# Gram products two chunks ahead, q's products kept in PSUM, and the leaf product on VectorE

## The edit

The Gram products of chunk m+2 are made near the end of chunk m, in another PSUM bank (`bank_t`); before they were those of chunk m+1 at the start of chunk m. The cross products move to the end of the chunk before. The SyncE queue issues `gram` before q's spreads, loads `grams` one chunk later than the rest, and waits for it and for `kqd` ahead of q's spreads. q's products stay in the PSUM bank that they come from, and `tmpq` and `tmps` go. The leaf product moves from GpSimd to VectorE, after `fours` and ahead of `z_init`. GpSimd's product beta k moves into the middle of `prepare`.

```diff
 # SyncE, grams_of(r, c, m, turns)
                 if turns is not None:
                     sp.wait_ge(leaf_in[1 - c], turns * 32)
                     sp.wait_ge(gram_in[1 - c], turns * 32)
-                    sp.wait_ge(gq_in[1 - c], turns * 32)
-                    sp.wait_ge(kqd_in[1 - c], turns * 32)
...
                 sp.dma_start(leafm[c][:], flat(leaf_dram, 0, (0, P), (1, LM))).then_inc(leaf_in[c], 32)
+                sp.wait_ge(gram_spread.sem, gram_spread.at(r, 16 * GRAM_PARTS))
+                if m is not None:
+                    sp.wait_ge(c_mm.sem, c_mm.at(m + 1, 0))
+                sp.dma_start(gram[c][:, 0:4 * P], flat(g8_dram, 0, (4 * P, P), (1, 4 * P))).then_inc(gram_in[c], 16)
...
+                if turns is not None:
+                    load_grams(1 - c, m)
+                    sp.wait_ge(gq_in[1 - c], turns * 32)
+                    sp.wait_ge(kqd_in[1 - c], turns * 32)
                 for i, k in ((2, 4), (1, 2)):
                     diagonal(gq_dram, i * 2 * GP, 0, k, 1, 2 * P, 2 * k * (ROW + 1), H * CH // (2 * k), gq_spread)
...
-                        grams_of(n * 2 + c + 1, 1 - c, n * 2 + c, n + 1)
+                        grams_of(n * 2 + c + 2, c, n * 2 + c, n + 1 + c)
 # GpSimd
-                leaf_matrix(m + 1, 1 - c, n + c)
...
+                prepare(m + 1, 1 - c, n + c, (2 * b + c + 1) % 4, next_beta_k)
 # TensorE, chunk
-                    pe.wait_ge(in_done[rc], (n + c) * 16 + 16)
-                    pe.wait_ge(x_cp.sem, x_cp.at(m, 0))
-                    pe.wait_ge(cs_used.sem, cs_used.at(m, 0))
-                    gram_heads(r, rc)
-                    cross_heads(m, c)
                     pe.wait_ge(z_ready.sem, z_ready.at(m, 2))
...
                     fours_turn(m)
+                    pe.wait_ge(in_done[c], n * 16 + 32)
+                    gram_heads(m + 2, c)
                     z_state(r, rc)
                     small_sum(m, rc if b or c or q is not None else 0, 1)
+                    pe.wait_ge(gs_cp.sem, gs_cp.at(m + 2, 1))
                     level_turn(m, 4, uc, 4)
                     pe.wait_ge(ut_cp.sem, ut_cp.at(m, 4))
                     z_cross()
                     experts(q, b, c, 3)
+                    pe.wait_ge(q_step.sem, q_step.at(m, 3))
+                    cross_heads(m + 1, rc)
 # ScalarE, chunk
                 turned_fours(m)
+                gram_copy(m + 2)
                 z_copy(m, c)
                 turned(m, 4, 4 * P)
                 experts(q, b, c, 3)
+                cross_copy(m + 1)
 # VectorE
+            def leaf_matrix(r, c, turn):
+                dve.wait_ge(decay_ready.sem, decay_ready.at(r, 1))
+                dve.wait_ge(leaf_in[c], turn * 32 + 32)
+                mul(leafm[c][:], leafm[c][:], decay[:]).then_inc(leaf_ready.sem, 1)
...
-                mul(blocks(tmps[:, 256:512], 4), blocks(bank_p[:, 0:256], 4), blocks(pre4, 4)).then_inc(cs_used.sem, 1)
+                mul(blocks(fours, 4), blocks(fours, 4), blocks(pre4, 4)).then_inc(q_made.sem, 1)
...
-                    mul(temp[1], cc[:, :, 1], span).then_inc(c_used.sem, 1)
-                    dve.wait_ge(c_used.sem, c_used.at(m, i))
-                    mark(add(rows[1], rows[1], temp[1]))
+                    link(mul(cc[:, :, 1], cc[:, :, 1], span))
+                    add(rows[1], rows[1], cc[:, :, 1]).then_inc(c_used.sem, 1)
...
                 fours(zq[last], pre[4][last][:], m)
+                leaf_matrix(r, rc, n + c)
                 z_init(r, rc, (four + 1) % 4, m)
```

More of the change, by code:

```diff
@@ L518, in recurrence_phase @@
         tmp = sb("tmp", HT)
-        tmpq = sb("tmpq", HT)
         uc = sb("uc", HT)
@@ L523, in recurrence_phase @@
         us = sb("us", HT)
-        tmps = xn[:, 9 * HID:11 * HID]
         wk = two("wk", HT)
@@ L586, in recurrence_phase @@
         s_ready = counted("s_ready", 4)
-        cs_used = counted("cs_used", 2)
+        q_made = counted("q_made", 2)
         o_ready = counted("o_ready", 1)
@@ L716, in diagonal, with load_grams @@
                              ).then_inc(spread.sem, 16)
+            def load_grams(c, m=None):
+                if m is not None:
+                    sp.wait_ge(cs_mm.sem, cs_mm.at(m, 2))
+                sp.dma_start(grams[c][:].rearrange("p (q n) -> p q n", q=6),
+                             flat(gq_dram, 0, (2 * P, P), (GP, 6), (1, P))).then_inc(gq_in[c], 32)
             def grams_of(r, c, m=None, turns=None):
@@ L746, in grams_of @@
                 if m is not None:
-                    sp.wait_ge(u_ready.sem, u_ready.at(m, 0))
+                    sp.wait_ge(u_ready.sem, u_ready.at(m + 1, 0))
                 sp.dma_start(leafm[c][:], flat(leaf_dram, 0, (0, P), (1, LM))).then_inc(leaf_in[c], 32)
+                sp.wait_ge(gram_spread.sem, gram_spread.at(r, 16 * GRAM_PARTS))
+                if m is not None:
+                    sp.wait_ge(c_mm.sem, c_mm.at(m + 1, 0))
+                sp.dma_start(gram[c][:, 0:4 * P], flat(g8_dram, 0, (4 * P, P), (1, 4 * P))).then_inc(gram_in[c], 16)
+                sp.dma_start(gram[c][:, 4 * P:8 * P].rearrange("p (q n) -> p q n", q=4),
+                             flat(g16_dram, 0, (2 * P, P), (GP, 4), (1, P))).then_inc(gram_in[c], 16)
+                if turns is not None:
+                    load_grams(1 - c, m)
+                    sp.wait_ge(gq_in[1 - c], turns * 32)
+                    sp.wait_ge(kqd_in[1 - c], turns * 32)
                 for i, k in ((2, 4), (1, 2)):
@@ L756, in grams_of @@
                                  flat(gram_dram, CH, (ROW + 1, HT), (1, 1))).then_inc(gq_spread.sem, 16)
[L757 to L762, removed]
                 sp.wait_ge(gq_spread.sem, gq_spread.at(r, 16 * GQ_PARTS))
                 if m is not None:
-                    sp.wait_ge(wk_ready.sem, wk_ready.at(m, 0))
+                    sp.wait_ge(wk_ready.sem, wk_ready.at(m + 1, 0))
                 sp.dma_start(kqd[c][:], flat(kqd_dram, 0, (0, P), (1, HT))).then_inc(kqd_in[c], 32)
[L767 to L770, removed]
             sp.sem_inc(gram_out.sem, gram_out.per)
@@ L779, in _ @@
             grams_of(0, 0)
+            grams_of(1, 1, turns=1)
             def pair(p):
@@ L790, in _ @@
             for c in range(2):
-                turns = NCH // 2 + 1 - c
+                turns = NCH // 2 + 1
                 sp.wait_ge(leaf_in[c], 32 * turns)
                 sp.wait_ge(gram_in[c], 32 * turns)
-                sp.wait_ge(gq_in[c], 32 * turns)
+                sp.wait_ge(gq_in[c], 32 * (turns - c))
                 sp.wait_ge(kqd_in[c], 32 * turns)
@@ L801, in _ @@
         def _(pool):
-            for s in (kb_ready, leaf_ready, decay_ready, span_ready, us_ready, wk_ready, ob_step, o_ready, pool_step):
+            for s in (kb_ready, decay_ready, span_ready, us_ready, wk_ready, ob_step, o_ready, pool_step):
                 pool.sem_inc(s.sem, s.per)
@@ L813, in beta_k, with prepare @@
                 pool.tensor_tensor(kb[c][:], inb[c][:, 0:HT], nb[c][:], ALU.mult).then_inc(kb_ready.sem, 1)
-            def prepare(r, c, turn, four, first=False):
+            def prepare(r, c, turn, four, then=None):
                 a = inb[c][:, 3 * HT:4 * HT]
@@ L835, in prepare @@
                 ins.then_inc(decay_ready.sem, 1)
-                if not first:
+                if then is not None:
                     pool.wait_ge(us_ready.sem, us_ready.at(r, -1))
@@ L862, in prepare @@
                         link(ins)
+                    if m == 4 and then is not None:
+                        then()
                 ins.then_inc(span_ready.sem, 1)
                 assert step[0] == POOL_STEPS
[L866 to L870, removed]
             pool.wait_ge(zeros, 2)
@@ L874, in _ @@
                 beta_k(c, 0)
-            prepare(0, 0, 0, 0, first=True)
-            leaf_matrix(0, 0, 0)
+            prepare(0, 0, 0, 0)
             pool.sem_inc(idx_cp.sem, idx_cp.per)
@@ L896, in chunk, with next_beta_k @@
                                      ).then_inc(idx_cp.sem, 1)
[L897 to L902, removed]
+                def next_beta_k():
+                    pool.wait_ge(ktr_mm.sem, ktr_mm.at(m, 1))
+                    if q is not None:
+                        pool.wait_ge(idx_cp.sem, idx_cp.at(q, b + 1))
+                        pool.wait_ge(y_mm.sem, y_mm.at(q, b * PER + 2 + c))
+                    beta_k(c, n + 1)
+                prepare(m + 1, 1 - c, n + c, (2 * b + c + 1) % 4, next_beta_k)
                 if q is not None:
@@ L968, in gram_heads @@
                     a, g = h % 4, h // 4
-                    mm = pe.matmul(bank_p[a * CH:(a + 1) * CH, g * ROW:(g + 1) * ROW].rearrange(
+                    mm = pe.matmul(bank_t[a * CH:(a + 1) * CH, g * ROW:(g + 1) * ROW].rearrange(
                         "p (x t) -> p x t", x=2), kb[c][:, h * CH:(h + 1) * CH], kq3(c)[:, :, h, :],
@@ L1115, in fours_turn @@
             def fours_turn(r):
-                pe.wait_ge(cs_used.sem, cs_used.at(r, 1))
```

(58 more changed lines are left out.)

## What the kernel has to compute

```python
def step(St, inp):
    kt, qt, vt, at, bt = inp
    Sk = jnp.einsum('bhij,bhj->bhi', St, kt)
    err = Sk - vt
    Sn = at[..., None] * St - (bt[..., None] * err)[..., None] * kt[:, :, None, :]
    ot = jnp.einsum('bhij,bhj->bhi', Sn, qt)
    return (Sn, ot)
...
x = x + attn(layernorm(x)) + ffn(layernorm(x))
```

## Where the time went without the edit

| what | value |
|---|---|
| median time of 3 runs | 3340.05 us |
| the profiled execution's own time | 3370.48 us |
| its span | 3368.6 us |
| mean granted clock of TensorE | 0.903 |
| PE busy | 2717.6 us (81%) |
| VectorE (DVE) busy | 2349.2 us (70%) |
| GpSimd (POOL) busy | 2170.6 us (64%) |
| ScalarE (ACT) busy | 1595.8 us (47%) |
| the leaf product on GpSimd, L870, x65 | 258.9 us busy, 3983 ns each, 369.2 us idle before it |
| 1000 to 3000 us: PE, DVE, ACT, POOL busy | 1594.36, 1446.00, 886.83, 1456.68 us |
| 1000 to 3000 us: DMA share | 0.69 |

### Its profile

The page is one execution under the profiler, slowest core; times in us unless marked ns, Lnnn a source line. Parts: engine busy times, 40 slices in busy tenths (PEclk is TensorE's granted clock), DMA queues, the critical chain, the costliest instruction groups (busy, mean ns, idle before and its releaser), DMA issues. The chain is left out here.

```text
span 3368.6 us, 65555 instructions
## 1 busy us (share of the span) xinstructions
PE 2717.6 (81%) x17728; PEld 2159.0 (64%) x17728; DVE 2349.2 (70%) x7232; ACT 1595.8 (47%) x3734; POOL 2170.6 (64%) x2987
## 2 busy tenths in 40 slices
PE   5999999556677787787787888777878887876899
PEld 3888888445556666665666667666656666664465
DVE  2888888665576786677766688767777776674455
ACT  2666666423344444444443454444444444442565
POOL 0555555477787777677666687766767876685222
PEclk7999999766689899899888999989999989998899
DMA  8535444545567767666767767657757767675653
GB/s 324 188 125 173 139 150 162 176 105 118 117 140 201 183 160 176 182 185 156 172 153 171 187 171 186 192 155 187 185 157 178 214 160 185 155 185 142 245 196 130
DMA packets 545239, 578.28 MB, mean 172 GB/s; under 512 B 253440, under 2 KB 461568, under 8 KB 524288
## 3 DMA queue, kind: packets, MB, share of 16 engines
q1 hardware_dynamic: 472944, 307.07, 36.7%
q0 software_dynamic: 18528, 140.79, 14.3%
q10 hardware_dynamic: 53424, 126.51, 11.3%
HBM read 421.63 MB, written 156.84 MB: 172 GB/s over the span
## 5 line engine op out<-in xcount | busy, mean ns | idle before, releaser
L1417 DVE TENSOR_TENSOR bank<-bank,tmp 128x112 f32<-128x112 f32 (+8 forms) x1984 | 482.7, 243 | 69.5 <-DVE tmp L1414 0.6
L414 DVE SCALAR_TENSOR_TENSOR st<-bank,cw,st 128x256 f32<-128x256 f32 x1152 | 463.1, 476 | 94.6 <-ACT st L380 94.6
L870 POOL TENSOR_TENSOR leafm<-leafm,decay 128x1792 f32<-128x1792 f32 x65 | 258.9, 3983 | 369.2 <-DMA leafm<-leaf_dram 367.5
L1414 DVE TENSOR_TENSOR tmp<-leafm,bank 128x112 f32<-128x112 f32 (+6 forms) x1792 | 398.1, 222 | 133.1 <-POOL leafm L870 36.2
L435 POOL TENSOR_TENSOR st<-st,sg 128x768 f32<-128x768 f32 x129 | 233.2, 1808 | 240.0 <-ACT sg L369 230.8
L345 PE MATMUL bank<-xn,w 128*128 x1536 | 358.3, 382 | 23.6 <-DVEq L400 23.6
L1055 PE MATMUL bank<-gram,uts 128*128 128x256 f32 x512 | 177.7, 453 | 233.0 <-ACT uts L1223 208.9
L1000 PEld LDWEIGHTS bank<-xn,wblk 128*112 128x112 f32 x2688 | 332.7, 186 | 22.6 <-issue 13.8
L1289 ACT ACTIVATE state<-state,tot 128x128 f32<-128x128 f32 x1024 | 313.2, 390 | 54.3 <-DVE state L1417 54.3
L1000 PE MATMUL bank<-xn,wblk 128*112 128x128 f32 x2688 | 337.6, 281 | 0.0
L345 PEld LDWEIGHTS bank<-xn,w 128*128 128x128 f32 x1536 | 291.4, 190 | 68.9 <-issue 23.7
(11 more groups left out here) (181 smaller groups left out, 5782.7 us busy)
## 6 DMA issues: line engine op xcount, KB each, us to landing
spill<-st SPq DMA_DIRECT2D x136, 640.0 KB, 7.1
inb<-spill ACTq DMA_DIRECT2D x66, 1024.0 KB, 5.9
leafm<-leaf_dram SPq DMA_DIRECT2D x65, 896.0 KB
gram<-g_dram SPq DMA_DIRECT2D x130, 256.0 KB
grams<-gq_dram SPq DMA_DIRECT2D x65, 384.0 KB
nb<-betas ACTq DMA_DIRECT2D x66, 256.0 KB, 6.2
ospill<-ob ACTq DMA_DIRECT2D x66, 256.0 KB, 3.4
kqd<-kqd_dram SPq DMA_DIRECT2D x65, 256.0 KB
```

The lines of the kernel that those rows point to most:

```text
L414: ins = dve.scalar_tensor_tensor(out=acc, in0=taps_ps[h % 2][i][:, tap:tap + BLK].rearrange("p (c t) -> p c t", c=CPP), scalar=cw[:, w0:w0 ...
L870: pool.tensor_tensor(leafm[c][:], leafm[c][:], decay[:], ALU.mult).then_inc(leaf_ready.sem, 1)
L1414: return dve.tensor_tensor(o, x, y, ALU.mult)
L1417: return dve.tensor_tensor(o, x, y, ALU.add)
```

## On the chip

The edit cost 9.9% of the run time.

The changed kernel takes 3666.01 us (median of 10 runs, 3649.6 to 3692.28), the kernel before beside it 3340.82 us. The ratio is 1.0991, 95% interval 1.0949 to 1.1034: 325 us slower. The profiled execution of the kernel before was one of its slower ones, 3370.48 us, so the two profiled spans lie only 287 us apart.

What follows compares the result with a forecast made beforehand. The prediction took a chain through VectorE, TensorE and ScalarE as the bound; 100 us off less 60 and 10 on gave 30 us of 2000, 45 us overall with leaf loads: 3295 us, between 3225 and 3375.

Steps and rivals of the forecast that it cites:

- What bounds the kernel: In the recurrence, some 70% of the run: no engine full, one chain through VectorE, TensorE and ScalarE, mostly VectorE.
- The way to the other side: SyncE queue's round nears 38 us or more and becomes the period: about 3410 us; slower by over 1% had 0.24.
- What comes off: VectorE's leaf waits and stretched adds in the recurrence: 35 + 16 + 22 + 30, about 100 us of 2000.
- The leaf waits of VectorE: VectorE waiting for GpSimd's leaf matrix: 34.8 us, plus half of 32.8 us put down to issue, in 2000 us.
- The stretched adds: VectorE's adds of q's products, slowed beside GpSimd's leaf product: 22 us for one add, 30 us for the others.
- What comes on: Added in the chunk: 60 us showing of VectorE's leaf product and 10 us for the Gram matmuls, of 2000 us.
- VectorE's product: Leaf product over 1792 columns: about 2.0 us, 2.5 with waiting, 135 us in 54 chunks; about 60 us shows.
- the later Gram matmuls: Gram matmuls ahead of the state matmuls take about half a microsecond of TensorE late in a chunk; charged 10 us.
- The sum: Over the recurrence: 100 - 60 - 10 = 30 us of 2000 saved, 35 us over the whole, 45 us with leaf loads.

## Looking back

### Why the prediction was wrong

The main cause: the changed order in the SyncE queue. The queue issues each chunk's DMAs in order and waits itself where one reads what another wrote, so its round through a chunk is a chain of its own. Two of its steps matter here: the load of the grams (q's block diagonals, from DRAM to SBUF), and q's spreads, the four DMAs that write a chunk's block diagonals for q to DRAM. The kernel before loaded the grams at the end of a round, and they landed mostly while the queue waited for `gs`, the Gram products copied by ScalarE, and sent them on: 1.7 us a round of waiting for grams were left. The change put the wait for the grams right behind their load, ahead of q's spreads, where it took 8.7 us a time. The wait for q's spreads stayed nearly as long as it was, 9.0 us a time against 8.1 us. The queue had 3.6 us of room in 37.0 us; the round became 41.9 us and set the period of all engines. Over the whole recurrence the rounds mean 37.3 and 41.5 us, about 270 of the 287 us between the two profiled executions. With the order undone in the changed kernel (a second DRAM buffer for q's block diagonals, so that q's spreads need not wait for the grams just loaded, and the spreads sent early) the ratio to the kernel before on the same chip was 1.005, against 1.099 for the whole change. With the new order alone put into the kernel before it was 1.101; that kernel also waited 3.3 us a round for kqd, its last load, to land, which the changed kernel does not, so the equal size is in part chance.

- **What bounds the kernel.** The prediction said that one chain through VectorE, TensorE and ScalarE goes round and no engine is full, and it added up only what comes off and on in that chain. This is the step that failed: the sum has no term for the round of the SyncE queue. In the kernel before the compute chain did set the period of most rounds, but with little to spare: the queue waited for `gs`, a compute result, in 37 of 53 rounds for 190 us. In the changed kernel it waited for `gs` once, 5.7 us, and was itself the bound.
- **The way to the other side.** The forecast did name the queue's round as the strongest way to slower, with 38 us and 3410 us. The mechanism was right, the size was not: 41.9 us and 3666 us. It worked out no price for the wait until the other buffer has landed; measured, that wait was 8.7 us a time, more than twice the queue's room. In one round of the trace 16.9 us lie between the issue of the grams' load and that of kqd's.
- **What comes off.** The leaf waits of VectorE were put at 51 us in 2000, 35 us for GpSimd and half of the 32.8 us put down to issue. The first came back as 263.6 us of waiting for the load of leafm, directly on VectorE; with the queue relieved of q's spreads only 0.8 us of it was left, so this term was right but for the queue. The second did not come off: the idle time put down to issue ahead of the leaf steps was 39.6 us in the changed kernel and 34.1 us in that without q's spreads. With the product back on GpSimd in the changed kernel the loss stayed (ratio 1.106) and VectorE waited 324.6 us for GpSimd instead. The stretched adds did come off: all adds of q's products took 184.4 us in 54 chunks before and 110.0 us in 48 after, 3.41 and 2.29 us a chunk, so 60 us of 54 chunks where 52 had been counted. The Trainium skill, SBUF — State Buffer, section "SBUF: two separate sides", says that a VectorE operation with two SBUF inputs and a GpSimd operation take their shared ports in turn, each for the whole instruction; the trace agrees (before, one add of 4.34 us beside GpSimd's product of 3.98 us, and a mean of 844 ns for this form; after, a mean of 377 ns over all adds of q's products into `zq`, with one operand in PSUM).
- **What comes on.** VectorE's product took 2.12 us, near the 2.0 us estimated. It does stand where VectorE waited for the cross products: that wait fell from 79.9 to 3.1 us, and it was as short, 3.2 us, without q's spreads, where no wait for the leaf load stood ahead of it. What the later Gram matmuls cost was not measured by itself.
- **The sum.** With the queue relieved of q's spreads (and q's small products left out of the result) the changed kernel took 0.956 of the kernel before. So the compute side was not what made it slower. Whether it gains the 1% that the sum gave it can't be told, as that kernel also moves less data.

The Trainium skill, DMA: Bandwidth & Descriptors, section "Rules for kernel authors", advises to issue a DMA early and to wait on its semaphore late. It says so of overlap with compute; here the overlap is between transfers, and the runs agree: with q's spreads early and their buffer doubled, the wait for them fell from 420.9 to 305.9 us in 2000, and the ratio from 1.099 to 1.005.

### What to carry to other kernels

Treat a queue that issues dependent DMAs in order as an engine of its own: its room is the time in which it waits for a compute engine, and not its busy share. Before a wait is added to such a queue, compare it with that room, and put a second DRAM buffer in the place of a wait for the first to be read. Then look at the round again: with the leaf product on GpSimd the buffer alone took the ratio from 1.106 to 1.054, and the rest of the loss went only when the spreads were sent early as well. When every engine and the DMA engines get less busy in the same stretch while the time grows, look for a serial round of waits.

### What the runs showed of the hardware

- A wait taken from the queue is not won in full. In the changed kernel with the leaf product on GpSimd, a second DRAM buffer for q's block diagonals took away 6.8 us of waiting a round, on the same chip, and the round fell by only 3.1 us. Issuing q's four spreads took 6.1 us a round instead of 2.5 us, a single one up to 8.6 us where 2.2 us had been the longest, and the wait behind leaf_dram's spreads grew from 102.3 to 176.0 us in 2000. In the changed kernel with two buffers and the spreads early, the Grams' landing took 374.9 us in 53 rounds against 118.6 us in the kernel before.
- Two chips differed by 3% on the same kernel: the kernel before took 3466 us on one and 3356 us on the other. VectorE's leaf step took 222 ns on both. What made the first slower is not shown: the time in which the 1 MB load of inb landed went with the kernel as much as with the chip (10.6 and 8.1 us on the first, 6.9 and 9.3 us on the other).
- VectorE's leaf product over two SBUF tiles had a mean of 2148 ns in the changed kernel and of 2338 ns in the run without q's spreads, where GpSimd was busier (1397 against 1147 us of 2000). No experiment separated the cause.
